# Normalising the second layer's softmax rows before their transposes, and pairing its output product

## The diff under test

The exponential of a row block now also accumulates the row sums; VectorE takes the reciprocal of these 128 sums and multiplies the block by it and by the mask, before the transposes. The ones leave the stationary operand, which now holds `v` twice (high, low, high, low). The product with `v` then gives 64 rows of finished heads, two equal halves of 32 rows, which ScalarE copies out; the output product's halves each use one of these two groups of rows, in one slot, in banks `ps_a` and `ps_d` (before `ps_a` and `ps_c`, in two slots). `wo1` and its staging hold four copies of 16 rows in place of two. TensorE does the transposes of layer 1 last in a slot; their high and low parts move to the following slot, early in the order of ScalarE and VectorE. Some pieces move by a slot.

```diff
-V1_T = (26,)
-V1 = (27,)
+V1_T = (27,)
+V1 = (28,)
 SCORE1 = (27, 1, QT)
 EXP1 = (28, 1, QT)
+NORM1 = (29, 1, QT)
 E1_T = (29, 1, QT)
-PV1 = (33,)
-SUMS1 = (34,)
-HEAD1 = (35, 1, 2)
-OUT1 = (38, 1, 2)
-X2_OUT = ((38,), (40,))
+E1_SPLIT = (30, 1, QT)
+PV1 = (34,)
+HEAD1 = (35,)
+OUT1 = (38,)
+X2_OUT = (38, 1, 2)
...
-                for k in range(2):
+                for k in range(4):
                     sp.dma_start(wo1_in[k * DK:(k + 1) * DK],
                                  L1_Wo.rearrange("(j i) n -> i j n", i=DK)).then_inc(s_wo1, 16)
...
-                a.activation(v1[:, :, 0:DK], ps_d[:, 0:QT * DK].rearrange("p (t d) -> p t d", d=DK),
+                a.activation(v1[:, :, 0:DK], ps_d[:, 0:QT * DK].rearrange("p (t d) -> p t d", d=DK), ACT.Copy)
+                a.activation(v1[:, :, 2 * DK:3 * DK], ps_d[:, 0:QT * DK].rearrange("p (t d) -> p t d", d=DK),
                              ACT.Copy).then_inc(a_v1, 1)
...
                 act.wait_ge(v_score1, at(l, 4, q + 1))
-                a.activation(e1[q][:], e1[q][:], ACT.Exp, scale=-1.0, bias=min1[:, q:q + 1]).then_inc(a_e1, 1)
+                wait(act, v_norm1, at(l, 4, 0))
+                a.activation(e1[q][:], e1[q][:], ACT.Exp, scale=-1.0, bias=min1[:, q:q + 1],
+                             accum_out=sum1[:, q:q + 1]).then_inc(a_e1, 1)
...
-            def sums1_out(l):
+            def head1_out(l):
                 act.wait_ge(p_o1, at(l, 1, 1))
-                act.wait_ge(v_k1lo, at(l, 1, 1))
-                a.activation(sums1, ps_c[0:4 * DK, :], ACT.Copy).then_inc(a_sums, 1)
+                wait(act, p_out1, at(l, 2, 0))
+                a.activation(head1_T, ps_c[0:4 * DK, :], ACT.Copy).then_inc(a_head1, 1)
...
                 for b, h in due(s, *LOGITS):
                     exp(b, h)
+                for l, q in due(s, *E1_SPLIT):
+                    e1_hi_out(l, q)
...
-                for l, _k in due(s, *SUMS1):
-                    sums1_out(l)
-                for l, q in due(s, *E1_T):
-                    e1_hi_out(l, q)
+                for l, _k in due(s, *HEAD1):
+                    head1_out(l)
...
-            def head1_out(l, k):
-                cols = slice(k * N, (k + 1) * N)
-                dve.wait_ge(a_sums, at(l, 1, 1))
-                wait(dve, p_out1, at(l, 2, 0))
-                v.reciprocal(head1_T[:, cols], sums1[2 * DK:4 * DK, cols]).then_inc(v_head1, 1)
-                dve.wait_ge(v_head1, at(l, 6, 3 * k + 1))
-                v.tensor_tensor(head1_T[:, cols], head1_T[:, cols], sums1[0:2 * DK, cols],
-                                ALU.mult).then_inc(v_head1, 1)
-                dve.wait_ge(v_head1, at(l, 6, 3 * k + 2))
-                v.tensor_tensor(head1_T[:, cols], head1_T[:, cols], mask_bc[0:2 * DK, cols],
-                                ALU.mult).then_inc(v_head1, 1)
+            def norm1(l, q):
+
+                dve.wait_ge(a_e1, at(l, 4, q + 1))
+                v.reciprocal(sum1[:, q:q + 1], sum1[:, q:q + 1]).then_inc(v_recip1, 1)
+                dve.wait_ge(v_recip1, at(l, 4, q + 1))
+                v.tensor_scalar(e1[q][:], e1[q][:], sum1[:, q:q + 1], cond_T[:, l, q:q + 1],
+                                ALU.mult, ALU.mult).then_inc(v_norm1, 1)
...
                 for b, g in due(s, *SHIFT):
                     shift_out(b, g)
+                for l, q in due(s, *E1_SPLIT):
+                    e1_lo_out(l, q)
+                for l, q in due(s, *NORM1):
+                    norm1(l, q)
                 for b, g in due_parts(s, O_NORM):
                     o_norm(b, g)
...
-                for l, k in due(s, *HEAD1):
-                    head1_out(l, k)
-                for l, q in due(s, *E1_T):
-                    e1_lo_out(l, q)
...
                 ps = use("d", v_e1lo, at(l, 4, q + 1))
-                pe.wait_ge(a_e1, at(l, 4, q + 1))
+                pe.wait_ge(v_norm1, at(l, 4, q + 1))
...
                 for t in range(QT):
-                    mm(ps_c[:], v1[:, t, :], e1_hi[:, t, :], start=(t == 0), stop=False)
-                    ins = mm(ps_c[:], v1[:, t, :], e1_lo[:, t, :], start=False, stop=(t == QT - 1))
+                    mm(ps_c[0:4 * DK, :], v1[:, t, :], e1_hi[:, t, :], start=(t == 0), stop=False)
+                    ins = mm(ps_c[0:4 * DK, :], v1[:, t, :], e1_lo[:, t, :], start=False, stop=(t == QT - 1))
...
-            def out1(r, t):
-                ps = use("ac"[t], v_x2, at(r, 2, t + 1))
-                pe.wait_ge(v_head1, at(r, 6, 6))
+            def out1(r):
+
+                for t in range(NT):
+                    use("ad"[t], v_x2, at(r, 2, t + 1))
+                pe.wait_ge(a_head1, at(r, 1, 1))
                 if r == 0:
                     pe.wait_ge(s_wo1sb, 4)
-                mm(ps[:], wo1[:, t * P:(t + 1) * P], head1_T, start=True, stop=True).then_inc(p_out1, 1)
+                for t in range(NT):
+                    rows = slice(2 * DK * t, 2 * DK * (t + 1))
+                    mm((ps_a, ps_d)[t][:], wo1[rows, t * P:(t + 1) * P], head1_T[rows, :],
+                       start=True, stop=True).then_inc(p_out1, 1)
...
                 for l, q in due(s, *SCORE1):
                     scores1(l, q)
-                for l, q in due(s, *E1_T):
-                    e1_transposes(l, q)
...
                     for l, t in due(s - part, *OUT_PRODUCT):
                         out_product(l, t, part)
+                for l, q in due(s, *E1_T):
+                    e1_transposes(l, q)
```

More of the change, by code:

```diff
@@ L55 @@
 K1_SPLIT = (26,)
-V1_T = (26,)
-V1 = (27,)
+V1_T = (27,)
+V1 = (28,)
 SCORE1 = (27, 1, QT)
 EXP1 = (28, 1, QT)
+NORM1 = (29, 1, QT)
 E1_T = (29, 1, QT)
-PV1 = (33,)
-SUMS1 = (34,)
-HEAD1 = (35, 1, 2)
-OUT1 = (38, 1, 2)
-X2_OUT = ((38,), (40,))
+E1_SPLIT = (30, 1, QT)
[3 more added lines that the diff above has]
+X2_OUT = (38, 1, 2)
 STORE = (41,)
 MODULATION, FIRST_WEIGHTS, LAST_WEIGHTS = -32, -32, -29
-GAINS, ONES, DIAGONAL, WEIGHTS1, WOUT_HI, WOUT_LO, WO1, V1_ONES = -27, -27, -12, -11, -9, 1, (2, 3, 5, 7), 9
+GAINS, ONES, DIAGONAL, WEIGHTS1, WOUT_HI, WOUT_LO, WO1 = -27, -27, -12, -11, -9, 1, (2, 3, 5, 7)
 F32 = mybir.dt.float32
@@ L130, in build @@
         w1 = sb("w1", [P, ET, 64 + DK])
-        wo1 = sb("wo1", [2 * DK, N])[:]
+        wo1 = sb("wo1", [4 * DK, N])[:]
         staging = ExitStack()
@@ L169, in build @@
         late_staging = ExitStack()
-        wo1_in = sb("wo1_in", [2 * DK, H, N], F32, late_staging)
+        wo1_in = sb("wo1_in", [4 * DK, H, N], F32, late_staging)
         w_out_in = sb("w_out_in", [P, KC, D], F32, late_staging)
@@ L179, in build @@
         k1 = sb("k1", [96, S1], F32R)[:]
-        head1_T = sb("head1_T", [2 * DK, S1])[:]
+        head1_T = sb("head1_T", [4 * DK, S1])[:]
         kv1 = sb("kv1", [64 + DK, S1])
-        sums1 = kv1[0:4 * DK]
-        v1 = sb("v1", [P, QT, P], F32R)
+        v1 = sb("v1", [P, QT, 4 * DK], F32R)
         e1 = [sb(f"e1_{q}", [P, S1]) for q in range(QT)]
         min1 = sb("min1", [P, QT])
+        sum1 = sb("sum1", [P, QT])
         e1_hi = sb("e1_hi", [P, QT, S1], F32R)
@@ L209, in build @@
                   "s_w1sb", "s_wo1sb", "s_gain"])
-        s_mod_rows, s_modT, s_whi, s_ones, s_ones1, s_wdiag = map(
-            sem, ["s_mod_rows", "s_modT", "s_whi", "s_ones", "s_ones1", "s_wdiag"])
+        s_mod_rows, s_modT, s_whi, s_ones, s_wdiag = map(
+            sem, ["s_mod_rows", "s_modT", "s_whi", "s_ones", "s_wdiag"])
         p_xT, p_qkv, p_heads, p_max, p_maxT, p_logit, p_o, p_wout = map(
@@ L219, in build @@
             sem, ["a_xms", "a_xln", "a_xy", "a_xnT", "a_raw", "a_sq", "a_ln", "a_y", "a_v", "a_headhi"])
-        a_e, a_oln, a_oy, a_ohi, a_q1, a_vT, a_k1hi, a_v1, a_e1, a_e1hi, a_sums = map(
-            sem, ["a_e", "a_oln", "a_oy", "a_ohi", "a_q1", "a_vT", "a_k1hi", "a_v1", "a_e1", "a_e1hi", "a_sums"])
+        a_e, a_oln, a_oy, a_ohi, a_q1, a_vT, a_k1hi, a_v1, a_e1, a_e1hi, a_head1 = map(
+            sem, ["a_e", "a_oln", "a_oy", "a_ohi", "a_q1", "a_vT", "a_k1hi", "a_v1", "a_e1", "a_e1hi", "a_head1"])
         v_ms, v_qkn, v_headlo, v_max, v_shift, v_oy, v_o, v_x1 = map(
             sem, ["v_ms", "v_qkn", "v_headlo", "v_max", "v_shift", "v_oy", "v_o", "v_x1"])
-        v_q1, v_k1, v_k1lo, v_v1, v_score1, v_e1lo, v_head1, v_x2 = map(
-            sem, ["v_q1", "v_k1", "v_k1lo", "v_v1", "v_score1", "v_e1lo", "v_head1", "v_x2"])
+        v_q1, v_k1, v_k1lo, v_v1, v_score1, v_e1lo, v_norm1, v_x2 = map(
+            sem, ["v_q1", "v_k1", "v_k1lo", "v_v1", "v_score1", "v_e1lo", "v_norm1", "v_x2"])
+        v_recip1 = sem("v_recip1")
         g_xhi, g_xlo, g_kgain, g_nt, g_y, g_olo, g_xn, g_x, g_pad0, g_pad = map(
@@ L285, in load_mask @@
             def load_mask(l):
-                wait(sp, v_head1, at(l, 6, 0))
                 wait(sp, v_k1, at(l, 1, 0))
@@ L627, in wo1_part @@
             def wo1_part(k):
-                dve.wait_ge(s_wo1, 32)
+                dve.wait_ge(s_wo1, 64)
                 cols = slice(k * N // 4, (k + 1) * N // 4)
@@ L632, in wo1_part @@
```

(55 more changed lines are left out.)

## The program it belongs to

```python
# layer 0, added to x
xn = rms_norm(x, g_norm) * (1 + scale) + shift          # scale, shift = cond @ W_emb + b_emb
q, k, v = heads(xn @ W_qkv); q, k = rms_norm(q, g_q), rms_norm(k, g_k)
o = softmax(q k^T * d**-0.5) v
x = x + o + o @ W_out
# layer 1, added to x
xt = transpose(x, (0, 2, 1))
q, k, v = xt @ Wq[1], xt @ Wk[1], xt @ Wv[1]
scores = q k^T * dk**-0.5
scores = scores * hmask + (1 - hmask) * -1e30           # hmask, vmask: mask by column, by row
attn = softmax(scores) * vmask
heads = tile(attn @ v, 16)
x = x + transpose(heads @ Wo)
```

## Baseline

| | |
|---|---|
| time, median of 3 runs | 594.3 us (593.94 to 599.28) |
| the profiled execution | 592.83 us, span 591.0 us |
| mean granted TensorE clock | 0.898 |
| TensorE matmul busy | 466.9 us (79%) |
| VectorE busy | 332.3 us (56%) |
| ScalarE busy | 282.6 us (48%) |
| GpSimd busy | 149.6 us (25%) |
| chain that ended last, by engine | PE 47%, DVE 15%, SPq 14%, ACT 9%, issue 8%, DMA 4% |

### Profiler output for the unedited kernel

One profiled execution on the slowest core, in us unless ns is written; L12 is line 12 of the kernel. 1 busy time (PEld: TensorE's weight loads), 2 busy tenths in 40 slices (PEclk: granted clock), 3 DMA queues, 4 the chain that ended last, 5 costly groups with the idle time before them and its releaser, 6 DMA issues.

```text
span 591.0 us, 8952 instructions
## 1 busy us (share of the span) xinstructions
PE 466.9 (79%) x2877; PEld 328.3 (56%) x2877; DVE 332.3 (56%) x577; ACT 282.6 (48%) x606; POOL 149.6 (25%) x315
## 2 busy tenths in 40 slices
PE   5395965979988988897889888987897678867663
PEld 1283754658666746684568566855675355544231
DVE  0742557444467836675576746584767366555334
ACT  3465444445476516662665456634753453362230
POOL 2585321342233233222233123320321000100000
PEclk9698979889999989998999879999999778968756
DMA  8903223225322332233324232323232323200100
GB/s 322 216 2 105 68 71 97 55 56 153 74 50 58 114 78 73 59 117 75 86 55 127 71 91 55 91 66 95 56 83 74 94 55 90 66 25 1 53 0 35
DMA packets 42325, 47.49 MB, mean 80 GB/s; under 512 B 8212, under 2 KB 33568, under 8 KB 42280
## 3 DMA queue, kind: packets, MB, share of 16 engines
q1 hardware_dynamic: 42280, 46.93, 29.1%
HBM read 17.41 MB, written 4.19 MB: 37 GB/s over the span
## 4 chain that ended last, share of the span: by engine, by line
PE 47%; DVE 15%; SPq 14%; ACT 9%; issue 8%; DMA 4%; POOL 1%; DVEq 0%; ACTq 0%
SPq L266 13%; PE ps_a L821 11%; PE ps_o L905 10%; PE ps_b L821 7%; DVE head_T L728 4%; DMA qk_stack<-heads_T 4%; PE ps_max L877 3%; PE ps_d L915 3%; PE ps_logit L891 3%; PE ps_d L936 2%; DVE maxima L663 2%; PE ps_c L930 2%; DVE e_lo L721 1%; ACT e_hi L540 1%; PE ps_c L947 1%
## 5 line engine op out<-in xcount | busy, mean ns | idle before, releaser
L496 ACT ACTIVATE e<-ps_logit 128x512 f32<-128x512 f32 x128 | 76.1, 594 | 172.3 <-PE ps_logit L891 172.1
L663 DVE TENSOR_REDUCE maxima<-ps_max 128x2 f32<-128x512 f32 x128 | 87.8, 687 | 113.6 <-PE ps_max L877 113.3
L877 PE MATMUL ps_max<-qk_stack 96*128 96x256 f32 x256 | 56.1, 302 | 37.9 <-DMA qk_stack<-heads_T 37.9
L877 PEld LDWEIGHTS ps_max<-qk_stack 96*128 96x128 f32 x256 | 49.0, 199 | 53.6 <-issue 37.5
L891 PE MATMUL ps_logit<-qk_stack 97*128 97x256 f32 x256 | 58.6, 312 | 2.0 <-ACT e L496 1.9
L391 POOL TENSOR_TENSOR o_lo<-o_n,o_hi 128x256 fp32r<-128x256 f32 x32 | 23.4, 732 | 130.3 <-ACT o_hi L510 130.3
L821 PE MATMUL ps_a<-wqkv_hi,xn_hi 128*128 128x512 f32 x96 | 44.1, 459 | 6.9 <-POOL xn_lo L369 6.9
L380 POOL TENSOR_TENSOR head_t<-head_y 128x16 f32<-128x16 f32 x32 | 10.7, 335 | 141.1 <-ACT head_y L480 140.7
L891 PEld LDWEIGHTS ps_logit<-qk_stack 97*128 97x128 f32 x256 | 42.6, 204 | 4.5 <-ACT e L496 3.0
L721 DVE TENSOR_TENSOR e_lo<-ps_d,e_hi 128x512 fp32r<-128x512 f32 x32 | 22.1, 690 | 37.6 <-ACT e_hi L540 37.5
L905 PE MATMUL ps_o<-e,v_all 128*32 128x256 f32 x512 | 42.0, 455 | 0.0
(11 more groups left out here) (139 smaller groups left out, 993.2 us busy)
## 6 DMA issues: line engine op xcount, KB each, us to landing
qk_stack<-heads_T SPq DMA_DIRECT2D x384, 64.0 KB, 2.0
x_in<-in_x_dram SPq DMA_DIRECT2D x8, 512.0 KB, 4.4
x<-in_x_dram SPq DMA_DIRECT2D x8, 512.0 KB, 3.5
out_dram<-x SPq DMA_DIRECT2D x8, 512.0 KB, 3.0
w_qkv_in<-in_L_cond_W_qkv_dram SPq DMA_DIRECT2D x4, 768.0 KB, 10.7
w_emb_in<-in_L_cond_W_emb_dram SPq DMA_DIRECT2D x4, 512.0 KB, 6.2
mask_bc<-in_cond_dram SPq DMA_DIRECT2D x8, 256.0 KB, 3.2
w_out_in<-in_L_cond_W_out_dram SPq DMA_DIRECT2D x1, 1024.0 KB, 18.6
```

Source lines behind the costliest of these rows:

```text
L496: a.activation(e[h % (2 * G)][:].rearrange("p t n -> p (t n)"), ps_logit[:], ACT.Exp).then_inc(a_e, 1)
L663: v.tensor_reduce(maxima[:, h // G, :, h % G], ps_max[h % 2][:].rearrange("p (t n) -> p t n", t=NT), AX.X, ALU.max).then_inc(v_max, 1)
L877: ins = mm(ps_max[h % 2][:, t * N:(t + 1) * N], q_stack[0:SHIFT_ROW, h, t * P:(t + 1) * P], k_stack[0:SHIFT_ROW, h, :], start=True, stop=True)
```

## On the chip

The edit cost 0.73% of the run time.

The changed kernel took 599.79 us (median; 596.25 to 607.7) against 594.64 us of the kernel before, a ratio of 1.0073 (95% interval 1.0048 to 1.0097). It is 0.7% slower, where 577 us was forecast. (Some executions of either kernel run in a slower state; the ratios leave these out and so differ a little from the quotient of the medians.) The profiled execution has a span of 594.6 us (before 591.0) at a mean granted TensorE clock of 0.879 (before 0.898).

A forecast was written before the change was run, and what follows sets the result against it. TensorE was taken as the busiest engine, still waiting mostly for VectorE's e_lo and the stack transfer. Mid-kernel, batch 6 and tail gains gave 594.3 - 10 - 4 - 4 = 576.3, say 577 us, range 564 to 592.

The forecast's parts named there:

- the new ring: Layer 1's loop within each slot, from logits through scaling to transposes: some 4.2 us, as long as the slots already were.
- the sum: The forecast's total over the whole kernel: 594.3 - 10 - 4 - 4 = 576.3, given as 577 us.
- 3 us for them in the tail: At the end, each transpose waits for a scaling of up to 0.69 us, taking 3 us back.
- 10 us were counted: Mid-kernel, most of the max products' 12.0 us wait for the stack transfer comes back, some 10 us.
- The tail: At the end, 5.45 us of head work go, paired output products save 1.7, scalings cost 3: net 4 us.
- the head of batch 6: Batch 6's head work, already standing in the chain, goes: about 4 us gained.
- The strongest way to the other side: VectorE's other work delays each of 32 transposes 0.9 us: 29 us lost against 18 gained, 605 us; slower had chance 0.08.

## Looking back

### Why the prediction was wrong

**The main cause.** The change wins what taking the head's work off VectorE can win, and spends it again on waits that its own new order makes on TensorE, and on the lower clock that goes with them. With only VectorE's reciprocals and multiplications on the heads taken out of the kernel before, it took 562.66 us against 595.43, 33 us less. The changed kernel does without them too and takes 599.79 us, so what it added costs some 36 us (ratios 1.0073 and 0.9467, of 594.6 us). Three parts of that were isolated by undoing them one at a time in the changed kernel (each difference is good to some 2 to 4 us by its interval):

- 11 us (ratio 0.9887 in place of 1.0073) came back when the first half of the x transposes was put in another PSUM bank. The last block's low part had moved one slot later, into the slot in which the x transposes want the same bank; TensorE stood 1.90 us there, with everything behind.
- 11 us (0.9891) came back when the row reciprocals and the scaling were left out. They stand between the low part of one block and the transposes of the next, and the transposes' wait for VectorE, 36.4 us in all, fell to 22.6 (21.1 before the change).
- 5 us (0.9989) came back when the transposes of v were put back ahead of the scores. Behind them, logits and scores wait 1.38 and 1.60 us one after the other, and TensorE's granted clock, which fell during the second wait, stood at 0.50, its lower level, for 6.8 us. Put back, they take one wait of 2.02 us, and 3.5 us at the lower level followed, with another 3.4 us 17 us later.

The first and the third together gave 18 us. If the second adds to them, which was not run, about 27 of the 36 us are accounted for; the rest wasn't isolated. Some 3 us of it lie ahead of slot 9 of batch 1, which starts at 161.7 us in the kernel before without the head's work and at 165.0 us in the changed one.

The traces also tell in which form the time is spent. A period is the time of 16 slots, one batch (61.2 us before the change, 61.8 after it, 56.2 in the kernel before without the head's work; means of five). Take from it TensorE's idle time and half of the time that its clock stood at the lower level (an estimate of what that level costs): 50.2 us are left in the kernel before, with or without the head's work, and 48.9 in the changed kernel. Without the head's work TensorE is idle 5.0 us a period and 2.1 us at the lower level; before the change it was 8.6 and 4.8, after it 8.9 and 8.2. So the change ends with as much idle time as it began with, and with more time at the lower clock.

**The step that failed** is the claim that the path between scores and heads would stay as long as it was: the new ring (logits, exponential, high part, low part, scaling, transposes) would take "some 4.2 us, as long as these slots are now". The ring was found, and its length was sized well: the scaling took 0.546 us where 0.69 was the bound, and slots 12 to 15 of the changed kernel last 4.1 us each (16.4 us). The other side of the comparison was wrong: before the change these four slots took 14.3 us, 3.6 each and not 4.2. Before the change the transposes already waited in a ring of the same kind, closed by the low part; the reciprocal and the scaling, 0.15 + 0.55 us, came on top of it. Leaving them out brought 11 us back, where the sum had put 3 us for them in the tail and nothing in mid-kernel.

**What the sum left out.** It followed the tile that is changed and not the bank that it lives in. The x transposes appear in none of its terms, though the diff shows the low part moving from the slot of its transposes to the next, and the order of the slots shows what stands there: 11 us. The move of the transposes of v by a slot, which the diff also shows, was not counted either: 5 us. And no term allowed for TensorE's clock.

**What was right, or mis-sized.** That the stack's transfers start late because of the head's work was right: without that work they start 2.5 us into their slot in place of 7.1. The path was another than the one named, which was that VectorE forms the heads just ahead of the low parts that are sent: those were written before the first reciprocal. The head's work delayed the maxima, and with them the shift rows, and then the mask's load, and the transfers stood behind both in the queue. The size was wrong too: 10 us were counted from TensorE's idle time of 12.0 us between 255 and 575 us, and the run without that work gave 25 us from slot 9 of batch 1 to slot 9 of batch 6 alone (280.8 us in place of 306.0). In that stretch of the kernel before, TensorE was idle 13.5 us for the stack; in the same slots it was idle another 4.0 us for a bank that VectorE had yet to read, and 17 us at a clock of 0.50, which cost, by the estimate of one half, 8.5 us. Together that is 26 us, and the run without the head's work has nearly none of it there. The idle time in one row was half of what the wait cost.

The tail was about right: 4 us net were counted, and from the start of the last batch's low part of k to the end it took 26.8 us in place of 32.1. There the head's 5.45 us are gone, and the two output products take 1.1 us in place of 3.8; a part of that is luck, since the clock there was 1.00 in place of 0.50, which no term had. From one block's transposes to the next block's it is 3.24 us in place of 2.52. Another 4 us were counted for the head of batch 6: from the last exponential to the end, where the heads of both last batches stand, the time fell by 8.5 us in all, 59.8 to 51.3.

**The strongest way to the other side** in the prediction was this ring, at 605 us. It was named but taken as unlikely; it made 11 of the some 36 us, not the 29 that were put on it there.

A rival for the net loss was the start: two added copies of a weight delayed the second batch's load and the first exponential by 4.6 us. Issued after that load they let slot 9 of batch 0 start 4.1 us earlier, but the time stayed (601.59 us, ratio 1.0091), and by slot 9 of batch 1 the lead was gone. So the place of these copies isn't the net cause; what else makes the changed kernel some 4 us late by then stays open.

The Trainium skill, "TensorE: Matmul & The Clock Gate", "Step-by-step: what each phase is for", says that weight loads may be pulled ahead but that matmuls stay in program order. The trace agrees: while the x transposes of the changed kernel waited 1.90 us for their bank, until 261.43 us, the product behind them in the order, whose bank had been read out by 253.5 us, did not start.

### What to carry to other kernels

Before work is moved off one engine's path, list for each piece that moves the buffer or bank that it frees, and look at who wants it next in the new slot; here a wait of 1.90 us held up everything behind it. Work that is put between two blocks that share one bank lengthens the ring that the bank makes, even on an engine with time to spare (here 3.24 us in place of 2.52 from block to block); compare the ring with the measured length of the slots as they are, not with a guess. And size a gain in a pipelined loop by the length of the stretch that holds the wait (here 17.0 us, against 12.0 without the head's work), not by the idle time in the waiting engine's row alone: here the clock that fell with the wait, and a second wait, made up the other half.

### What was not expected of the hardware

Where TensorE's clock falls moved with the schedule here. In the changed kernel the clock fell to 0.50 during the second of two short waits (1.38 and 1.60 us) and stayed there for 6.8 us. With one wait of 2.02 us in their place, it was 0.51 for 3.5 us, but 17 us later it stood at 0.50 for another 3.4 us, and half of what slots 9 to 11 had gained was gone again in slots 16 to 18. Which of the waits before it let the clock fall there was not isolated.
